# Local attention layers: the mask added by VectorE, query norms in the exponential's scale

## The chip, the cores and the metric

The program runs on all 8 cores of one Trainium2 chip. Batch element b is worked on by cores 2b and 2b+1; in the last part of the program each of the two owns a stretch of 640 token positions. The metric is the device time in microseconds of the slowest core.

## What is computed

The reference chains two blocks on `x` (4 batches, 1024 tokens, width 256). The change touches only the last part, `_L1_ffn_ref`: two layers, each with windowed attention and a gated MLP. Cut to the attention (8 heads of 64, window 128):

```python
h = shift_token(x)
q, k, v = split(h @ wqkv)                    # per head
q = l2norm(q) * q_scale;  k = l2norm(k) * k_scale
q, k = rotary_xpos(q, k)                     # t*cos*s + rotate_half(t)*sin*s   (k: /s)
sim = (q * 8.0) @ [k of previous window, k of this window].T
sim = where(mask, -max, sim)                 # causal, and at most 128 back
x = x + softmax(sim) @ [v previous, v this] @ wo
```

The l2norm divides a row by its length. For q this is one positive number per token and head. It scales a row of `sim` and commutes with the rotation.

## The kernel before

The program is a sequence of stages, each a block in which every engine has its own instruction list, joined by semaphores. The order of the work is written out by hand: `body(i, attend, more)` in `window_stage` (from L1336) holds, for each engine, the calls for window i and window n = i+1 in a fixed order. No planner moves anything. Between two stages all engines meet at a barrier.

`window_stage` runs once per layer, `mlp_stage` after each. The first layer has 6 windows of 128 tokens (`skip=1`: window 0 only provides keys and values for window 1), the second has 5 (`skip=0`: in window 0 only the last 4 rows attend, `FEW`, and only to their own 128 keys). One window with its engines:

- POOL copies the token-shifted input into `gx` (L1413), then for q (x=0) and k (x=1) multiplies by the cosine table into `ta` (L1419) and adds `ta` to `tb` (L1423).
- TensorE (PE): `project_q` (L1435), `project_k` (L1443), `project_v` (L1452), 16, 16 and 4 passes; `squares` (L1458) sums squares over a head with a block matrix, all 128 partitions of a head block getting the same sum; `turn` (L1463) is rotate_half; `scores(i, r)` works on half r of the heads: per parity e first a bf16 matmul with the identity that writes the mask into the bank (L1475), then the products q·k onto it (L1481); `transposes` (L1494), `values` (L1510), `output` (L1522).
- ACT: `square` (L1575), `scaled` (copy with the learned scale, L1580), `roots` (L1584, L1586: Ln, then Exp of minus one half of it, on q and k norms together, 1024 columns, each behind a table load), `exps` (L1599, from PSUM, bias = minus the row maximum, summing), copies (`turned` L1605, attention output L1629, values L1591).
- DVE: `norms` (L1646), `rotated` (L1652, sine table), `finish` (L1659: q = tb·norm·8; L1661: k), `maxima` (L1666, one reduction per bank), `normalise` (L1673, L1675), `turned` (L1682), `add` (L1687).

The value projection and `output` share one PSUM bank, so output waits for the value copy (`s_ve`). SyncE only issues the next layer's weight loads here.

## Time and profile before

| | us |
|---|---|
| median of 3 runs (lowest, highest) | 896.41 (895.81, 900.42) |
| the profiled execution, slowest core | 899.9 |
| its span (core 1), first to last instruction | 898.1 |
| spans of cores 0 to 7 | 887.4, 898.1, 888.0, 892.0, 893.6, 891.3, 893.7, 894.0 |
| busy in the span: PE, PEld, DVE, ACT, POOL | 741.0, 453.5, 445.6, 390.9, 100.4 |
| stretch of the first, second local layer | 556 to 679, 733 to 846 |

Starts of the first scores of each attended window (the mask matmul on TensorE), core 1, in us from the span's start. First layer: 584.24, 602.24, 621.31, 640.37, 659.66. Second layer: 748.20, 766.51, 790.41; the difference of two neighbours is the period of a window. All times are from one execution, on its slowest core. PEld is TensorE's weight load, which overlaps its matmuls; "PEclk" or "clock" is the granted share of TensorE's 2.4 GHz.

### The profile page before, as it was taken

The page shows a single profiled execution, that of the slowest core. Times are in us where ns is not written, and L with a number is a line of the kernel's source. Part 1 is how long each engine was busy: PE and PEld are TensorE (multiplying, and loading weights), DVE is VectorE, ACT ScalarE, POOL GpSimd, SP SyncE. Part 2 cuts the span into 40 slices and gives each one's busy share as a digit, 9 for nine tenths or more (in the row PEclk, how much of TensorE's full clock was granted, in tenths as well). Part 3 has the DMA queues.
Part 4 walks back from the last instruction along what each step waited for, and adds up shares of the span by engine and source line. Part 5 has one row for each costly group of instructions (what it writes and reads, how often), then busy time and mean ns, then how long its engine had stood idle before and what let it go on. Part 6 is the DMA issues. An engine that isn't in the chain of part 4 may idle for free. (4 is left out here: it accounts for less than half of the span.)

```text
span 898.1 us, 12065 instructions; the slowest of 8 cores (887.4 to 898.1 us)
## 1 busy us (share of the span) xinstructions
PE 741.0 (83%) x4160; PEld 453.5 (50%) x4160; DVE 445.6 (50%) x1132; ACT 390.9 (44%) x849; POOL 100.4 (11%) x135
## 2 busy tenths in 40 slices
PE   5956999989758889679977595799986988999587
PEld 2512343433227877665645243466654764666476
DVE  3759777830343545633085554366651324466322
ACT  2410556567432434221232442666653427466441
POOL 1060000020000000000000000533310012242000
PEclk9865899989978999778999888999997998799989
DMA  8470920000400000001000521400000000000000
GB/s 222 162 152 3 196 76 13 8 9 13 139 2 1 2 1 2 0 2 48 0 1 0 175 107 40 160 1 1 2 1 0 1 0 1 1 1 2 0 1 24
DMA packets 25068, 35.24 MB, mean 39 GB/s; under 512 B 5304, under 2 KB 16056, under 8 KB 24880
## 3 DMA queue, kind: packets, MB, share of 16 engines
q1 hardware_dynamic: 25008, 34.47, 13.9%
q8 instruction: 34, 0.56, 0.3%
q14 instruction: 26, 0.21, 0.1%
HBM read 28.18 MB, written 3.70 MB: 35 GB/s over the span
## 5 line engine op out<-in xcount | busy, mean ns | idle before, releaser
L815 ACT ACTIVATE ca_pt<-ca_p_s 128x512 f32<-128x512 f32 (+3 forms) x192 | 79.7, 497 | 77.2 <-PE ca_p_s L689 65.9
L652 PE MATMUL ca_p<-ca_ks,ca_qs 96*128 96x512 bf16 (+3 forms) x152 | 51.0, 361 | 19.0 <-PEq L96 9.0
L833 DVE CUSTOM_DVE_ANT_0 g_Y<-ca_p,g_mqk 128x256 f32<-128x256 f32 (+3 forms) x98 | 45.6, 491 | 20.4 <-PE ca_p L652 12.2
L686 PE MATMUL ca_p_s<-ca_qs,ca_ks 99*128 99x512 bf16 (+3 forms) x192 | 52.1, 341 | 2.3 <-DMA ca_qs<-ca_mt 2.1
L1599 ACT ACTIVATE lo_pr<-lo_p_s,lo_nm 128x256 f32<-128x256 f32 (+1 forms) x80 | 36.0, 463 | 36.2 <-DVE lo_nm L1666 36.2
L652 PEld LDWEIGHTS ca_p<-ca_ks,ca_qs 96*128 96x128 bf16 x152 | 14.3, 100 | 60.2 <-DVE ca_mp L833 22.1
L698 PE MATMUL ca_p_o<-ca_pt,ca_vg 128*32 128x512 f32 (+3 forms) x384 | 42.0, 510 | 0.1
L1666 DVE TENSOR_REDUCE lo_nm<-lo_p_s 128x2 f32<-128x512 f32 (+1 forms) x40 | 24.7, 658 | 32.1 <-PE lo_p_s L1481 32.1
L836 DVE TENSOR_REDUCE ca_mp<-ca_p 128x1 f32<-128x512 f32 x54 | 35.2, 681 | 6.2 <-PE ca_p L652 5.8
L1419 POOL TENSOR_TENSOR lo_ta<-lo_xe,g_tab 128x512 f32<-128x512 f32 x22 | 27.9, 1269 | 73.1 <-ACT lo_xe L1580 71.5
L1423 POOL TENSOR_TENSOR lo_tb<-lo_tb,lo_ta 128x512 f32<-128x512 f32 x22 | 28.8, 1308 | 55.6 <-issue 51.0
L2338 DVE SCALAR_TENSOR_TENSOR ml_hh<-ml_p_a,g_ml_vec,ml_ge 128x320 f32<-128x320 f32 (+1 forms) x24 | 12.4, 518 | 44.4 <-ACT ml_ge L2301 44.4
L1435 PE MATMUL lo_p_q<-lo_gx,g_lo_wq 128*128 128x128 f32 x176 | 26.9, 317 | 8.6 <-POOL lo_gx L1413 8.6
L2301 ACT ACTIVATE ml_ge<-ml_p_g,g_ml_vec 128x320 f32<-128x320 f32 (+1 forms) x24 | 12.1, 503 | 46.5 <-PE ml_p_g L2265 46.5
L1435 PEld LDWEIGHTS lo_p_q<-lo_gx,g_lo_wq 128*128 128x128 f32 x176 | 25.2, 228 | 11.3 <-POOL lo_gx L1413 10.5
L1646 DVE TENSOR_SCALAR lo_n<-lo_p_ss 128x512 f32<-128x512 f32 x22 | 15.1, 688 | 31.6 <-PE lo_p_ss L1458 31.6
L1458 PE MATMUL lo_p_ss<-lo_sq,g_blk 128*128 128x512 f32 x44 | 24.0, 628 | 6.3 <-ACT lo_sq L1575 6.3
L2265 PE MATMUL ml_p_a<-ml_hn,g_ml_w 128*128 128x320 f32 (+1 forms) x96 | 28.7, 423 | 0.6 <-DVE ml_hn L2324 0.6
L686 PEld LDWEIGHTS ca_p_s<-ca_qs,ca_ks 99*128 99x128 bf16 x192 | 19.1, 100 | 19.0 <-ACT ca_pt L815 6.9
L1494 PE MATMUL lo_p_t<-g_ident,lo_pr 128*128 128x128 f32 (+1 forms) x152 | 24.5, 282 | 4.8 <-DVE lo_pt L1682 4.7
L1153 ACT ACTIVATE li_pr<-li_p_s,li_nm 128x128 f32<-128x128 f32 x64 | 22.6, 378 | 12.6 <-DVE li_nm L1273 12.6
L1007 PE MATMUL li_p_q<-li_gx,g_li_wq 128*128 128x128 f32 x128 | 21.4, 322 | 7.7 <-POOL li_gx L985 7.7
(372 smaller groups left out, 1657.9 us busy)
## 6 DMA issues: line engine op xcount, KB each, us to landing
g_ml_w<-in_mlp_w_dram SPq DMA_DIRECT2D x2, 1536.0 KB, 13.7
ca_qs<-part_dram SPq DMA_DIRECT2D x18, 128.0 KB, 5.2
ca_ks<-part_dram SPq DMA_DIRECT2D x18, 128.0 KB, 6.6
g_wmod<-in_wmod_dram SPq DMA_DIRECT2D x1, 1536.0 KB, 13.4
part_dram<-sp_part SPq DMA_DIRECT2D x6, 256.0 KB, 2.6
part_dram<-g_part SPq DMA_DIRECT2D x6, 256.0 KB, 2.5
g_tab<-in_tab_dram SPq DMA_DIRECT2D x1, 1536.0 KB, 12.3
g_ml_w<-in_mlp_w_dram SPq DMA_DIRECT2D x2, 768.0 KB, 14.2
```

What stands on the lines that cost most here:

```text
L652: pe.matmul(bank[:, 0:c1 - c0], qs[r][0:R0, j, t * P:(t + 1) * P], ks[r][0:R0, j, c0:c1], start=True, stop=True).then_inc(s_s1, 1)
L686: ins = pe.matmul(p_s[j][:, c0:512], ks[u][0:R0 + 3, j, kt * P:(kt + 1) * P], qs[u][0:R0 + 3, j, n * 512 + c0:(n + 1) * 512], start=True, ...
L698: pe.matmul(p_o[32 * j:32 * j + 32, c0:512], vg[u][:, kt, j, :], pt[:, st % 2, j, c0:512], start=(kt == 0), stop=(kt == 4 * n + 3), tile_p ...
L815: act.activation(pt[:, st % 2, j, c0:512], p_s[j][:, c0:512], ACT.Exp).then_inc(s_ex, 1)
L833: ins = dve.tensor_tensor_reduce(kept[:, n % 2, 0:c1 - c0], bank[:, 0:c1 - c0], mqk[:, 512 - (c1 - c0):512], 1.0, -3.0e38, ALU.add, ALU.ma ...
L836: ins = dve.tensor_reduce(mp[:, t, c, j:j + 1], bank[:, 0:c1 - c0], AX_X, ALU.max)
L1419: pool.tensor_tensor(halves(ta[:, x]), halves(xe[:, x]), t_, ALU.mult).then_inc(s_a, 1)
L1423: pool.tensor_tensor(tb[:, x, :], tb[:, x, :], ta[:, x, :], ALU.add).then_inc(s_ad, 1)
L1435: ins = pe.matmul(p_q[:, m * WIN:(m + 1) * WIN], wq[:, k, m * P:(m + 1) * P], gx[:, k, :], start=(k == 0), stop=(k == DK - 1))
L1599: act.activation(pr[q, r, e, mi, 0:kw], p_s[e][q, mi * KW:mi * KW + kw], ACT.Exp, bias=nm[q, r, e, mi:mi + 1], accum_out=sm[q, r, e, mi:mi ...
L1666: dve.tensor_reduce(nm[0:nq(i), r, e, :], grid(p_s[e], i), AX_X, ALU.max, negate=True).then_inc(s_mx, 1)
L2265: ins = pe.matmul(pp[m % 2][:, :], w1[:, k, x, m * P:(m + 1) * P], hn[:, k, :], start=(k == 0), stop=(k == DK - 1))
```

## The change

`scores` no longer writes the mask: the products start their banks, and wait for `s_raw` (bank read by DVE) where they waited for the exponentials. `maxima` becomes, per bank, two operations that add the mask (now f32, a table of 9 windows' width) to 256 columns, write the sums to `pr` in SBUF and give the maximum; then, behind a wait on them, one small operation forms minus maximum times inverse norm. `exps` reads and writes `pr` in SBUF, with the inverse norm (times 8) as its scale.

Squares of q are summed the other way round (the squares are the weights, two columns of the block matrix move), so that the norms of 8 heads stand in 8 columns beside the 512 of k; `roots` works on 520 columns. `finish` handles k only, POOL's addition writes q straight to `qt`. Window 0 of the first layer has no q work at all; window 0 of the second layer has it for its 4 rows only.

```diff
+NEG_RAW = -1e24
...
+n2 = s.sb("n2", [P, 2, 512 + HEADS])
...
+def kinds(i):
+    return (0, 1) if i >= skip else (1,)
+
+def units(i):
+    return max(0, 2 * i - skip)
...
+def unit(i, x):
+    return units(i) + (x if i >= skip else 0)
+
+def part(t, i, x):
+    return halves(t)[:, :, WIN - nq(i):WIN] if x == 0 and few(i) else halves(t)
...
+            for x in kinds(i):
+                pool.wait_ge(s_x1, unit(i, x) + 1)
+                pool.wait_ge(s_ad, unit(i, x))
+                pool.tensor_tensor(part(ta[:, x], i, x), part(xe[:, x], i, x), table(i, x, 0), ALU.mult).then_inc(s_a, 1)
+                pool.wait_ge(s_a, unit(i, x) + 1)
+                pool.wait_ge(s_rt, unit(i, x) + 1)
+                if x == 0:
+                    pool.wait_ge(s_sc, NJ * att(i))
+                    own = slice(WIN - nq(i), WIN)
+                    pool.tensor_tensor(qt[:, :, own], part(tb[:, 0], i, 0), part(ta[:, 0], i, 0), ALU.add).then_inc(s_ad, 1)
+                else:
+                    pool.wait_ge(s_ke, i)
+                    pool.tensor_tensor(tb[:, 1, :], tb[:, 1, :], ta[:, 1, :], ALU.add).then_inc(s_ad, 1)
...
     def _(pe):
...
-                    ins = pe.matmul(p_q[:, m * WIN:(m + 1) * WIN], wq[:, k, m * P:(m + 1) * P], gx[:, k, :],
+                    ins = pe.matmul(p_q[:, m * WIN + own:(m + 1) * WIN], wq[:, k, m * P:(m + 1) * P], gx[:, k, own:],
...
         def squares(i, x):
-            pe.wait_ge(s_sq, upto(i, 2, x + 1))
-            pe.wait_ge(s_n, upto(i, 2, x))
-            pe.matmul(p_ss[:, :], g["blk64"][:, :], sq[:, x, :], start=True, stop=True).then_inc(s_ss, 1)
+            pe.wait_ge(s_sq, unit(i, x) + 1)
+            pe.wait_ge(s_n, unit(i, x))
+            if x == 0:
+                for m in range(HM):
+                    ins = pe.matmul(p_ss[0:nq(i), 2 * m:2 * m + 2], sq[:, 0, (m + 1) * WIN - nq(i):(m + 1) * WIN],
+                                    g["blk64"][:, 0:P:DH], start=True, stop=True)
+            else:
+                ins = pe.matmul(p_ss[:, :], g["blk64"][:, :], sq[:, 1, :], start=True, stop=True)
+            ins.then_inc(s_ss, 1)
...
         def scores(i, r):
...
             if r == 0:
-                pe.wait_ge(s_qe, i + 1)
+                pe.wait_ge(s_ad, unit(i, 0) + 1)
...
-            mk = mask[:, 0 if off(i) == 0 else 1 if off(i) == WIN else 2 + slot(i), 0:kw]
             for e in range(2):
-                pe.wait_ge(s_ex, upto(a, NE, ((r - 1) * 2 + e + 1) * MH if r else 0))
-                pe.matmul(grid(p_s[e], i), idb[:, last], mk.rearrange("p (o n) -> p o n", o=1).to_broadcast([P, MH, kw]),
-                          start=True, stop=False)
+                pe.wait_ge(s_raw, upto(a, NE, ((r - 1) * 2 + e + 1) * MH if r else 0))
             for mi in range(MH):
                 m = r * MH + mi
                 for e in range(2):
                     own = slice(64 * e, 64 * e + 64)
-                    ins = pe.matmul(p_s[e][0:nq(i), mi * KW:mi * KW + kw], qt[own, m, last], kt[own, m, 0:nk(i), :], start=False,
-                                    stop=(mi == MH - 1), tile_position=(64 * e, 0))
+                    ins = pe.matmul(p_s[e][0:nq(i), mi * KW:mi * KW + kw], qt[own, m, last], kt[own, m, 0:nk(i), :], start=True,
+                                    stop=True, tile_position=(64 * e, 0))
                     if mi == MH - 1:
                         ins.then_inc(s_sc, 1)
...
-        project_q(0)
-        squares(0, 0)
-        turn(0, 0)
+        if skip == 0:
+            project_q(0)
+            squares(0, 0)
+            turn(0, 0)
...
         def roots(i):
-            act.wait_ge(s_n, 2 * i + 2)
-            act.activation(n2[:, :, :], n2[:, :, :], ACT.Ln, scale=float(2 ** LN_SHIFT)).then_inc(s_rn, 1)
+            act.wait_ge(s_n, units(i + 1))
+            keys, both = n2[:, i % 2, 0:512], n2[:, i % 2, :]
+            pieces = [keys] if i < skip else [keys, root_q(i, 0, HEADS, 1)] if few(i) else [both]
+            for t in pieces:
+                ins = act.activation(t, t, ACT.Ln, scale=float(2 ** LN_SHIFT))
+            ins.then_inc(s_rn, 1)
             act.wait_ge(s_rn, upto(i, 2, 1))
-            act.activation(n2[:, :, :], n2[:, :, :], ACT.Exp, scale=-0.5, bias=g["bias"][:, 1:2]).then_inc(s_rn, 1)
+            for t in pieces:
+                ins = act.activation(t, t, ACT.Exp, scale=-0.5, bias=g["bias"][0:t.shape[0], 1:2])
+            ins.then_inc(s_rn, 1)
...
         def exps(i, r, e):
             j = 2 * r + e
             act.wait_ge(s_mx, upto(att(i), NJ, j + 1))
-            act.wait_ge(s_tr, NJ * att(i))
             q, kw = slice(0, nq(i)), nk(i) * P
             for mi in range(MH):
-                act.activation(pr[q, r, e, mi, 0:kw], p_s[e][q, mi * KW:mi * KW + kw], ACT.Exp,
-                               bias=nm[q, r, e, mi:mi + 1], accum_out=sm[q, r, e, mi:mi + 1]).then_inc(s_ex, 1)
+                act.activation(pr[q, r, e, mi, 0:kw], pr[q, r, e, mi, 0:kw], ACT.Exp, bias=nm[q, r, e, mi:mi + 1],
+                               scale=root_q(i, 2 * (r * MH + mi) + e, 1, 1),
+                               accum_out=sm[q, r, e, mi:mi + 1]).then_inc(s_ex, 1)
...
         def norms(i, x):
-            dve.wait_ge(s_ss, upto(i, 2, x + 1))
-            dve.wait_ge(s_qe if x == 0 else s_ke, i)
-            dve.tensor_scalar(n2[:, x, :], p_ss[:, :], NORM2_MIN, None, ALU.max).then_inc(s_n, 1)
+            dve.wait_ge(s_ss, unit(i, x) + 1)
+            if x == 0:
+                dve.tensor_scalar(root_q(i, 0, HEADS, 1), p_ss[0:nq(i), 0:HEADS], NORM2_MIN, 1.0 / 64.0,
+                                  ALU.max, ALU.mult).then_inc(s_n, 1)
+            else:
+                dve.tensor_scalar(n2[:, i % 2, 0:512], p_ss[:, :], NORM2_MIN, None, ALU.max).then_inc(s_n, 1)
...
-        def finish(i, x):
-            dve.wait_ge(s_ad, upto(i, 2, x + 1))
+            dve.wait_ge(s_ro, unit(i, x) + 1)
+            if x == 0:
+                dve.wait_ge(s_ad, unit(i - 1, 0) + 1 if i > skip else 0)
+            else:
+                dve.wait_ge(s_ke, i)
+            dve.tensor_tensor(part(tb[:, x], i, x), part(p_ro, i, x), table(i, x, 1), ALU.mult).then_inc(s_rt, 1)
+
+        def finish(i):
+            dve.wait_ge(s_ad, unit(i, 1) + 1)
             dve.wait_ge(s_rn, 2 * i + 2)
             dve.wait_ge(s_sc, NJ * att(i))
-            if x == 0:
-                dve.scalar_tensor_tensor(qt[:, :, :], halves(tb[:, 0]), 8.0, halves(n2[:, 0]), ALU.mult, ALU.mult).then_inc(s_qe, 1)
-            else:
-                dve.tensor_tensor(kt[:, :, slot(i), :], halves(tb[:, 1]), halves(n2[:, 1]), ALU.mult).then_inc(s_ke, 1)
+            dve.tensor_tensor(kt[:, :, slot(i), :], halves(tb[:, 1]), halves(n2[:, i % 2, 0:512]), ALU.mult).then_inc(s_ke, 1)
         def maxima(i, r):
+            q, kw = slice(0, nq(i)), nk(i) * P
+            kind = 4 if few(i) else 0 if off(i) == 0 else 1 if off(i) == WIN else 2 + slot(i)
+            mk = mask[q, kind * KW:kind * KW + kw]
             for e in range(2):
-                dve.wait_ge(s_sc, upto(att(i), NJ, 2 * r + e + 1))
-                dve.tensor_reduce(nm[0:nq(i), r, e, :], grid(p_s[e], i), AX_X, ALU.max, negate=True).then_inc(s_mx, 1)
+                j = 2 * r + e
+                dve.wait_ge(s_sc, upto(att(i), NJ, j + 1))
+                if att(i):
+                    dve.wait_ge(s_tr, upto(att(i) - 1, NJ, j + 1))
+                for mi in range(MH):
+                    dve.tensor_tensor_reduce(pr[q, r, e, mi, 0:kw], p_s[e][q, mi * KW:mi * KW + kw], mk, 1.0, -3.0e38,
+                                             ALU.add, ALU.max, mr[q, r, e, mi:mi + 1]).then_inc(s_raw, 1)
+                dve.wait_ge(s_raw, upto(att(i), NE, (j + 1) * MH))
+                dve.scalar_tensor_tensor(nm[q, r, e, :], mr[q, r, e, :], -1.0, root_q(i, 2 * r * MH + e, MH, 2),
+                                         ALU.mult, ALU.mult).then_inc(s_mx, 1)
...
-        for x in range(2):
+        for x in kinds(0):
             norms(0, x)
             rotated(0, x)
-        for x in range(2):
-            finish(0, x)
+        finish(0)
...
-tables = [("mask", [P, 4, 2 * WIN], d["mask"], BF16), ("tab", [P, 4, WIN + OWN], d["tab"]), ("half", [P, 2], d["half"])]
+tables = [("mask", [P, 9 * WIN], d["mask"]), ("tab", [P, 4, WIN + OWN], d["tab"]), ("half", [P, 2], d["half"])]
...
+    c["mask"] = [np.concatenate([first[h]] + [x for m in (((prev1, cur), (prev, cur))[h], (cur, prev), (prev, cur)) for x in m]
+                        + [np.roll(first[h], -PAD, 0)[:, 0:P]], 1).astype(np.float32) for h in range(2)]
```

## Rows read from the trace of the kernel before

**Rows 1.** The head of the page: span, instructions, spans of all cores.

```profile
span 898.1 us, 12065 instructions; the slowest of 8 cores (887.4 to 898.1 us)
```

**Rows 2.** Core 1 by stretch: engines' busy us (instructions), granted clock, DMA share, GB/s.

```profile
515.00:525.00 10.00, 9.63 (x19) 4.36 (x20) 8.27 (x12) 5.23 (x8) 0.00 (x0) 0.82 0.76 281
...
603.00:622.00 19.00, 18.35 (x130) 12.37 (x130) 12.21 (x21) 13.00 (x29) 6.48 (x6) 1.00 0.00 1
...
767.00:787.00 20.00, 19.74 (x106) 14.56 (x106) 9.39 (x19) 10.46 (x25) 3.08 (x3) 0.74 0.00 1
```

**Rows 3.** Timeline of TensorE, one window: start, us, engine, line, operation, output<-inputs.

```profile
622.89 2.05 PE L1522 MATMUL lo_p_v<-lo_os,g_lo_wo 128*128 128x128 f32 x16
...
626.57 0.59 PE L1475 MATMUL lo_p_s<-g_mask,g_idb 128*128 128x512 bf16 x2
...
627.10 1.14 PE L1481 MATMUL lo_p_s<-lo_kt,lo_qt 64*128 64x256 f32 x8
...
638.89 1.09 PE L1510 MATMUL lo_p_o<-lo_pt,lo_v 128*64 128x128 f32 x16
...
641.96 2.05 PE L1522 MATMUL lo_p_v<-lo_os,g_lo_wo 128*128 128x128 f32 x16
```

**Rows 4.** Timeline of ScalarE in the same window.

```profile
631.50 0.60 ACT L1575 ACTIVATE lo_sq<-lo_p_q 128x512 f32<-128x512 f32 x1 [0.57 <-PE lo_p_q L1443]
...
636.84 1.15 ACT L1586 ACTIVATE lo_n<-lo_n,g_bias 128x1024 f32<-128x1024 f32 x1
...
640.06 0.60 ACT L1629 ACTIVATE lo_os<-lo_p_o 128x512 f32<-128x512 f32 x1 [1.58 <-PE lo_p_o L1510]
...
640.55 0.59 ACT L1591 ACTIVATE lo_v<-lo_p_v 128x512 f32<-128x512 f32 x1
```

**Rows 5.** Timeline of VectorE and GpSimd, same window; the first is of window 0.

```profile
570.59 0.69 DVE L1659 SCALAR_TENSOR_TENSOR lo_qt<-lo_tb,lo_n 128x512 f32<-128x512 f32 x1 [2.79 <-ACT lo_n L1586]
...
628.02 1.26 POOL L1419 TENSOR_TENSOR lo_ta<-lo_xe,g_tab 128x512 f32<-128x512 f32 x1 [6.66 <-ACT lo_xe L1580]
...
628.26 1.29 DVE L1666 TENSOR_REDUCE lo_nm<-lo_p_s 128x2 f32<-128x512 f32 x2 [1.25 <-PE lo_p_s L1481]
...
634.99 1.27 POOL L1423 TENSOR_TENSOR lo_tb<-lo_tb,lo_ta 128x512 f32<-128x512 f32 x1 [5.70 <-issue]
...
637.76 1.26 POOL L1423 TENSOR_TENSOR lo_tb<-lo_tb,lo_ta 128x512 f32<-128x512 f32 x1
...
638.08 1.49 DVE L1659 SCALAR_TENSOR_TENSOR lo_qt<-lo_tb,lo_n 128x512 f32<-128x512 f32 x1 [0.75 <-ACT lo_n L1586]
```

**Rows 6.** VectorE: timeline of the causal stage, and the reciprocal's group (busy us, mean ns).

```profile
55.34 0.42 DVE L833 CUSTOM_DVE_ANT_0 g_Y<-ca_p,g_mqk 128x256 f32<-128x256 f32 x1
55.68 0.08 DVE L833 DVE_READ_ACCUMULATOR2_ANT ca_mp<- 128x1 f32 x1
...
L1673 DVE RECIPROCAL lo_sm<-lo_sm 128x2 f32<-128x2 f32 x16 | 2.5, 157 | 0.0
```

**Rows 7.** Groups of instructions on ScalarE by form: busy us, mean ns, idle before.

```profile
L815 ACT ACTIVATE ca_pt<-ca_p_s 128x256 f32<-128x256 f32 x32 | 9.8, 387 | 9.1 <-PE ca_p_s L689 9.1
...
L1599 ACT ACTIVATE lo_pr<-lo_p_s,lo_nm 128x256 f32<-128x256 f32 x32 | 14.8, 476 | 15.1 <-DVE lo_nm L1666 15.1
```

**Rows 8.** Timeline at the starts of both layers and around the slow window.

```profile
556.45 3.49 PE L1435 MATMUL lo_p_q<-lo_gx,g_lo_wq 128*128 128x128 f32 x16 [5.69 <-POOL lo_gx L1413]
...
563.48 1.26 POOL L1423 TENSOR_TENSOR lo_tb<-lo_tb,lo_ta 128x512 f32<-128x512 f32 x1 [0.97 <-POOL lo_ta L1419]
...
569.71 2.05 PE L1435 MATMUL lo_p_q<-lo_gx,g_lo_wq 128*128 128x128 f32 x16 [0.93 <-POOL lo_gx L1413]
...
748.20 0.58 PE L1475 MATMUL lo_p_s<-g_mask,g_idb 128*4 128x256 bf16 x2 [3.20 <-DVE lo_qt L1659]
...
766.51 0.59 PE L1475 MATMUL lo_p_s<-g_mask,g_idb 128*128 128x512 bf16 x2 [1.80 <-issue]
...
790.41 0.59 PE L1475 MATMUL lo_p_s<-g_mask,g_idb 128*128 128x512 bf16 x2 [0.37 <-issue]
```

More of the change, by code:

```diff
@@ L1344, in window_stage @@
         wq, wk, wv, wo, gam = (g[f"{tag}_{n}"] for n in "wq wk wv wo gam".split())
-        mask, idb, tab = (g[n] for n in "mask idb tab".split())
+        mask, tab = (g[n] for n in "mask tab".split())
         gx = s.sb("gx", [P, DK, WIN])
@@ L1393, in nk, with table, root_q @@
             return 1 if few(i) else KW // P
-        def grid(t, i):
-            return t[0:nq(i), :].rearrange("p (m n) -> p m n", m=MH)[:, :, 0:nk(i) * P]
+        def kinds(i):
[6 more added lines that the diff above has]
+            return halves(t)[:, :, WIN - nq(i):WIN] if x == 0 and few(i) else halves(t)
+        def table(i, x, row):
+            first = WIN + off(i) + (WIN - nq(i) if x == 0 else 0)
+            size = nq(i) if x == 0 else WIN
+            return tab[:, 2 * x + row:2 * x + row + 1, first:first + size].to_broadcast([P, HM, size])
+        def root_q(i, h0, n, step):
+            return n2[0:nq(i), i % 2, 512 + h0:512 + h0 + (n - 1) * step + 1:step]
         def across(t, i):
@@ L1439, in project_k @@
                 def project_k(i):
[L1440 removed]
+                    pe.wait_ge(s_gx, i + 1)
+                    pe.wait_ge(s_x1, unit(i, 1))
                     for m in range(HM):
@@ L1455, in squares @@
                 def squares(i, x):
-                    pe.wait_ge(s_sq, upto(i, 2, x + 1))
-                    pe.wait_ge(s_n, upto(i, 2, x))
-                    pe.matmul(p_ss[:, :], g["blk64"][:, :], sq[:, x, :], start=True, stop=True).then_inc(s_ss, 1)
+                    pe.wait_ge(s_sq, unit(i, x) + 1)
[7 more added lines that the diff above has]
+                    ins.then_inc(s_ss, 1)
                 def turn(i, x):
-                    pe.wait_ge(s_x1, upto(i, 2, x + 1))
-                    pe.wait_ge(s_rt, upto(i, 2, x))
-                    pe.matmul(p_ro[:, :], g["rot64"][:, :], xe[:, x, :], start=True, stop=True).then_inc(s_ro, 1)
+                    pe.wait_ge(s_x1, unit(i, x) + 1)
+                    pe.wait_ge(s_rt, unit(i, x))
+                    pe.matmul(part(p_ro, i, x), g["rot64"][:, :], part(xe[:, x], i, x), start=True, stop=True).then_inc(s_ro, 1)
                 def scores(i, r):
@@ L1711, in body @@
                         add(i)
-                for x in range(2):
+                for x in kinds(0):
                     norms(0, x)
                     rotated(0, x)
-                for x in range(2):
-                    finish(0, x)
+                finish(0)
                 if skip == 0:
@@ L2478, in constants @@
     c["blkk"] = (c["blkr"] / fetched_of[(i // RA) % 2][None, :]).astype(np.float32)
-    cur = np.where(i[None, :] > i[:, None], NEG, 0.0)
-    prev = np.where(i[None, :] < i[:, None], NEG, 0.0)
-    none = np.full((P, P), NEG)
-    no_pad = np.where(i[None, :] < PAD, NEG, 0.0)
+    cur = np.where(i[None, :] > i[:, None], NEG_RAW, 0.0)
+    prev = np.where(i[None, :] < i[:, None], NEG_RAW, 0.0)
+    none = np.full((P, P), NEG_RAW)
+    no_pad = np.where(i[None, :] < PAD, NEG_RAW, 0.0)
     cur0 = np.where(i[:, None] >= PAD, np.minimum(cur, no_pad), cur)
     prev1 = np.minimum(prev, no_pad)
-    c["mask"] = [bf(np.stack([np.concatenate(m, 1) for m in (((cur0, none), (cur, prev))[h], ((prev1, cur), (prev, cur))[h],
-                                                             (cur, prev), (prev, cur))], 1)) for h in range(2)]
+    first = [np.concatenate(((cur0, none), (cur, prev))[h], 1) for h in range(2)]
+    c["mask"] = [np.concatenate([first[h]] + [x for m in (((prev1, cur), (prev, cur))[h], (cur, prev), (prev, cur)) for x in m]
+                                + [np.roll(first[h], -PAD, 0)[:, 0:P]], 1).astype(np.float32) for h in range(2)]
     half = np.arange(0, DH, 2, dtype=np.float32)
@@ L2570 @@
     d = dict(t)
-    for name in ("idb", "mkq", "mask"):
+    for name in ("idb", "mkq"):
         d[name] = t[name].bitcast(BF16)
```

39 lines of the change are left out of this document (13 added, 26 removed).

## The prediction

> **What bounds the kernel now.** I read the page's head first: the slowest core's span is 898.1 us, the fastest has 887.4 [rows 1]. The cores run the same program and don't exchange data, so the slowest sets the time. The profiled execution took 899.9 us, 1.8 us more than its span; the median of the three timed runs is 896.41 us. My sum is made on the span and then taken off the median.
>
> The busy time by stretch says where the edits lie: in a whole window of a local layer, 19 us long, TensorE is busy 18.35 us (the first figure; its weight loads are the second), VectorE (DVE) 12.21, ScalarE (ACT) 13.00, GpSimd (POOL) 6.48 [rows 2]. So TensorE looks like the bound, but the timeline shows a loop through all four engines. I cut it at the start of `output` (O). From O=622.89 TensorE runs output, the next window's project_q, mask and scores of the second half, transposes, squares of q, project_k; its end lets ACT square k at 631.50, O+8.61 [rows 3, 4]. From there: squares matmul, norms, Ln, table load, Exp (ends 637.99), then DVE scales q at 638.08, k after it, and scores and output follow; the next O is at 641.96, 10.46 later. 8.61+10.46 = 19.07 us, the period. The DVE operation on q takes 1.49 us, as POOL's addition began 0.3 us ahead of it, and 0.69 us at 570.59 without one [rows 5].
>
> **The change, second part of the loop (square k to the next output, 10.46 us now).** The Ln and Exp shrink from 1024 to 520 columns. An Exp with bias takes 1150 ns on 1024 columns and 476 on 256 [rows 4, 7], 0.88 ns per column, so each loses 0.44 us; the q scaling (1.4 us from its start to that of k's) leaves DVE. With that ACT's Exp would end near +5.6 after square k, which is no longer last. Late next are three others, worked from the same rows [rows 4, 5]:
> - POOL: add q begins 3.49 after square k (634.99), and add k ends 4.03 later (639.02); then k's scaling and two wake-ups, 0.9 (0.69 as at 570.59 and 0.1 each), then scores without mask, 1.06: 9.48.
> - TensorE [rows 3]: the values of the second half start at +7.39 (638.89), 0.88 long, then scores 1.06: 9.33.
> - ACT [rows 4]: output also waits for the value copy, which shares its bank. The copy of the attention output starts 1.17 after the values (640.06), the value copy 0.49 later and takes 0.59, and a wake-up is 0.1: 7.39+1.17+0.49+0.59+0.1 = 9.74.
> The last one ends it: 10.46 becomes 9.74, minus 0.72. POOL's addition now writes q directly; same operation, same length.
>
> **First part (output to square k, 8.61 us now).** TensorE loses the mask matmul: 0.53 us here (626.57 to 627.10) [rows 3]. Squares of q become four matmuls with the squares as weights and two columns; in two passes each that is eight weight loads. Output's sixteen passes and project_q's sixteen fill the 3.68 us from O to the mask, 0.115 each [rows 3], so eight take 0.92, against 0.86 for the two wide passes (0.43 each); below, nothing; above, at half clock, 1.8. I take 0.9. By TensorE alone square k comes at 8.61-0.53+0.04 = 8.12.
> But DVE's maxima grow. A 256-column add-and-maximum runs 0.34 us until its accumulator read starts, which takes 0.08 [rows 6]; two of them, a wait on its own result and a two-element multiplication of 0.17 (a two-element reciprocal is 0.157 [rows 6]) give 0.97 to the first half-maximum, against half of the 1.29, and 1.9 to both, against 1.29 [rows 5]. The new wait stands on DVE with the other pair of maxima behind it, and ACT's exponentials wait for both. Exponentials now read SBUF and have bias and scale per partition: a per-partition bias costs 0.09 (476 against 387 ns at 256 columns [rows 7]). Bounds for the pitch: 0.45 us as now, or 0.57 with another 0.09 and 0.03 for SBUF; I take 0.52.
> Scores start at O+3.68, DVE's maxima 1.17 after (O+4.85). The first pair ends at 5.62. The small multiplication has both operands in SBUF, and POOL's multiplication of q has run since O+5.13 (628.02) and lasts 1.26, to 6.39 [rows 5]. The nearest row is the 1.49 us one above, blocked until POOL ended. No row shows it on two elements; its end is 5.82 unblocked, 6.5 blocked. I take blocked. Then the second pair is at 7.42, the exponentials run 6.55 to 7.59 and 7.59 to 8.63, and square k is at 8.70. Unblocked the exponentials end at 8.1 and TensorE decides, 8.12.
> So the period is 8.70+9.74 = 18.44, rounded 18.4, saving 0.65; unblocked 17.86, saving 1.2.
> The Trainium skill, "SBUF — State Buffer", section "Who interferes with whom", says that a DVE instruction with two SBUF inputs contends with a GpSimd instruction that reads SBUF, whatever its size, for the whole instruction, and one with a single SBUF input doesn't. By that the small multiplication is blocked (18.4) while the add-and-maximum isn't. The 1.49 us agree for 512 columns [rows 5]; for two, no run here shows it yet.
>
> **The layers around it.** First local layer: window 0 attends nothing, so its whole query branch goes. Today project_q starts at 556.45, then follow project_k, k's addition on POOL, the input copy, and project_q of window 1 at 569.71 [rows 8]. Without q, project_k starts at 556.45 and the rest follows as q's did: k's addition is then at the place of the row at 563.48, ending 564.74 [rows 8], copy 0.53, project_q at 565.35: minus 4.36. Window 1: POOL's addition was lengthened by DVE's q scaling (the same lock the other way), minus 0.4, so its scores come 4.75 earlier. First period (18.0 us in the table of starts above): mask and the wait for exponentials go from TensorE (1.7 us), but DVE's chain takes nearly all back (exponentials end at +9.15, was 9.13 for square k); the second part saves 0.43 only, as no output stands there: minus 0.35. Three more periods (19.07, 19.07, 19.29): 0.65+0.65+0.87 = 2.2. The last window hangs on maxima, exponentials and normalisation, where what TensorE gains DVE loses: 0. Layer sum 7.3.
> Second layer: window 0 has four queries. ACT's square and scaling of q shrink from 512 to 16 columns (0.4 us each by the slope above), squares and rotation on TensorE to short passes (0.7): project_k starts 1.5 earlier. Ln and Exp lose 0.44 each but come in two pieces (0.2 more each), and DVE's q scaling goes (0.6): scores come at 745.5 instead of 748.20 [rows 8]: 2.7, plus 0.5 for its mask, 0.5 for the next, 0.44 for POOL's unblocked addition: 4.15. Three periods: 1.95. Sum 6.1.
> The mask table grows from 262 to 590 KB; its load sits in the stage before, whose transfers end by 525 long before the layer's first matmul at 556.45 [rows 2, 8]: hidden; without that cover 0.33 MB at 281 GB/s is 1.2 us.
> Total 7.3+6.1 = 13.4: span 884.7, that execution 886.5, median 896.4-13.4 = **883.0 us**.
>
> **The rivals.**
> A, forecast: small multiplication blocked, 18.4 us windows: 883.0. Own range 880 to 887.
> B, not blocked, 17.86 us windows: six steady ones save 0.55 more and the first period 0.75: 4.0 more, 879.0. With it goes a kinder clock: the 767 to 787 stretch was granted 0.74 [rows 2], and its window took 23.9 us (766.51 to 790.41 [rows 8]) against 19.07. Were that dip gone, up to 4.8 less.
> C, DVE's chain takes most back: pitches of 0.57 and two more blocked multiplications (0.7 each) per window. The seven windows then save nothing and only the removed q work counts, 4.36+4.15: 887.9; against it, DVE's busy 12.21 of 19 [rows 2] leaves room.
> D, slower: the clock. TensorE loses wide bf16 columns, gets two-column matmuls and short waits, and falls to 1.2 GHz (granted 0.5) inside steady windows. The price is the 4.8 us of the window above. The saving is used up at 13.4/4.8 = 2.8, so from three more half-clock windows on; at four, 902. Against it: every steady window now runs at 1.00 with TensorE busy 18.35 of 19, and would be at 17.3 of 18.4.
> The Trainium skill, "TensorE: Matmul & The Clock Gate", Part 1, says that the throttled state is the default and activity releases it; the rows of 0.74 and 1.00 agree that both occur here. By it D is possible in kind.
>
> **How the numbers follow.** A 0.50, B 0.24, C 0.19, D or another loss 0.07 (of it 0.02 within the bound). About 0.5% (4.5 us) is what a measurement of this kernel can tell. Range: from B's 879.0 with part of a dip gone, 877, to C's 887.9 with a microsecond of clock, 889. Faster 0.92, same 0.03, slower 0.05.
>
> **What would show it.** The steady period by the starts of output: 18.4 (A), 17.9 (B), 19 (C). The small DVE multiplication's length beside POOL: about 0.9 or 0.17. ACT's square k waiting for exponentials (A) or for project_k (B). Output waiting for the value copy. First layer's project_q of window 1 some 9 us after the layer's first matmul, not 13.3. I am wrong if the granted clock in steady windows is below 1, or if exponentials pitch above 0.57.

## The result and the profile after

The changed kernel takes 885.6 us (median of 4 executions, 884.48 to 886.3 in the undisturbed ones) against 896.84 us for the kernel before, measured beside it. The ratio is 0.9865, with a 95% interval of 0.9835 to 0.9895: 1.35% faster. The forecast was 883.0 us. Executions in which some cores ran at a lower TensorE clock than the rest are left out of the ratios, and the second group of experiments below met such a clock throughout, so it is read by single stretches of the trace only.

The page of the changed kernel and its table of cores (span, mean granted clock) begin so:

```profile
span 882.6 us, 12192 instructions; the slowest of 8 cores (878.4 to 882.6 us)
...
core 3: 882.4 us, clock 0.903
```

Before, the slowest core stood at 898.1 us [rows 1] and core 3 at 892.0. I compare core 3 with core 3, as the slowest core of before had begun its first local layer 6.3 us later than core 3 (555.87 against 549.62 us), which no edit touches. The table gives the stretches between the starts of GpSimd's input copies, one per window, and the start of the following MLP as the end of the last window. The last window's stretch also holds the work on it before its attention, so it is twice as long.

```
core 3, us               win 0  win 1  win 2  win 3  win 4  last   sum
layer 1, before          13.55  14.18  18.96  19.06  19.06  39.10  123.91
layer 1, after            9.10  13.75  18.12  18.54  18.55  39.45  117.51
layer 2, before          11.82  20.34  21.87  19.06         40.13  113.22
layer 2, after           11.72  16.97  18.31  18.54         42.94  108.48
```

Layer 1 gained 6.4 us and layer 2 4.7 us; what follows layer 2 lost 2.2 (51.1 us from the MLP's start to the end before, 53.3 after), the rest gained 0.7: 9.6 in all on this core. The medians, each of the slowest core, fell by 11.2; the 1.6 more are not in this core's layers and lie most likely in which core is slowest and how late it begins them.

A steady window is 18.54 us long, against 19.07 [rows 3]. First TensorE's timeline in such a window of the changed kernel (core 7; start, duration, engine, line, operation, output<-inputs, the idle time before it and what ended that):

```profile
612.20 2.02 PE L1550 MATMUL lo_p_v<-lo_os,g_lo_wo 128*128 128x128 f32 x16 [0.19 <-ACT lo_v L1626]
614.06 1.95 PE L1459 MATMUL lo_p_q<-lo_gx,g_lo_wq 128*128 128x128 f32 x16
615.94 1.13 PE L1509 MATMUL lo_p_s<-lo_kt,lo_qt 64*128 64x256 f32 x8
...
617.49 0.95 PE L1485 MATMUL lo_p_ss<-g_blk,lo_sq 128*128 128x2 f32 x8
618.31 2.03 PE L1468 MATMUL lo_p_q<-lo_gx,g_lo_wk 128*128 128x128 f32 x16
...
621.60 1.12 PE L1488 MATMUL lo_p_ss<-lo_sq,g_blk 128*128 128x512 f32 x2 [0.75 <-ACT lo_sq L1604]
...
630.74 1.46 PE L1550 MATMUL lo_p_v<-lo_os,g_lo_wo 128*128 128x128 f32 x11 [0.19 <-ACT lo_v L1626]
```

The mask's matmuls are gone (0.53 us at 626.57 in [rows 3]). Output waits 0.19 us for the value copy on ScalarE, as forecast. TensorE finished project_k at about 620.3 and did four transposes, but then waited 0.75 us for the square of k; before, the square waited for project_k [rows 4]. Why the square is late is on VectorE, GpSimd and ScalarE of the same window:

```profile
617.30 1.27 POOL L1437 TENSOR_TENSOR lo_ta<-lo_xe,g_tab 128x512 f32<-128x512 f32 x1 [6.37 <-ACT lo_xe L1609]
...
612.82 0.16 DVE L1713 SCALAR_TENSOR_TENSOR lo_nm<-lo_mr,lo_n 128x2 f32<-128x2 f32 x1
...
617.10 0.42 DVE L1710 CUSTOM_DVE_ANT_0 lo_pr<-lo_p_s,g_mask 128x256 f32<-128x256 f32 x1 [0.71 <-PE lo_p_s L1509]
...
617.91 0.67 DVE L1713 SCALAR_TENSOR_TENSOR lo_nm<-lo_mr,lo_n 128x2 f32<-128x2 f32 x1
...
619.30 0.16 DVE L1713 SCALAR_TENSOR_TENSOR lo_nm<-lo_mr,lo_n 128x2 f32<-128x2 f32 x1
...
618.62 0.60 ACT L1633 ACTIVATE lo_pr<-lo_pr,lo_nm,lo_n 128x256 f32<-128x256 f32 x1 [1.40 <-DVE lo_nm L1713]
...
620.97 0.57 ACT L1604 ACTIVATE lo_sq<-lo_p_q 128x512 f32<-128x512 f32 x1
```

The same two-element multiplication takes 0.16 us alone and 0.67 us at 617.91, until GpSimd's operation has ended (617.30 plus 1.27 is 618.57). The add-and-maximum at 617.10 overlaps that operation and stays at 0.42. The four exponentials start 0.585 us apart, and the square of k follows the last one without a gap, at 8.77 us after output; from there to the next output 9.77 us: 8.77+9.77 = 18.54.

The clock is the other half of the story. Stretches of core 3 (busy us and instruction count by engine, then the granted clock of TensorE):

```profile
767.00:786.00 19.00, 18.05 (x132) 12.81 (x130) 12.04 (x36) 13.22 (x28) 6.53 (x7) 1.00 0.00 1
...
804.00:815.00 11.00, 7.59 (x58) 5.23 (x56) 8.09 (x31) 6.12 (x19) 0.74 (x1) 0.90 0.01 2
815.00:829.00 14.00, 9.86 (x56) 8.12 (x56) 1.56 (x3) 1.65 (x3) 0.00 (x0) 0.50 0.00 0
829.00:838.00 9.00, 4.15 (x8) 2.34 (x8) 1.56 (x4) 4.95 (x6) 0.00 (x0) 0.50 0.01 2
```

Steady windows are granted full speed (2.4 GHz). From 815 us on, in the last window, it is half (1.2 GHz), and stays so into the MLP. Rows of TensorE's timeline there (core 3, the changed kernel, and below it the kernel before at the like places of its last window):

```profile
813.73 1.09 PE L1522 MATMUL lo_p_t<-g_ident,lo_pr 128*128 128x128 f32 x4 [2.74 <-DVE lo_pt L1730]
815.56 1.98 PE L1538 MATMUL lo_p_o<-lo_pt,lo_v 128*64 128x128 f32 x16 [0.73 <-issue]
...
823.99 3.78 PE L1550 MATMUL lo_p_v<-lo_os,g_lo_wo 128*128 128x128 f32 x16 [0.69 <-ACT lo_os L1664]
```

```profile
829.03 0.63 PE L1494 MATMUL lo_p_t<-g_ident,lo_pr 128*128 128x128 f32 x4 [1.48 <-DVE lo_pt L1682]
830.39 1.98 PE L1510 MATMUL lo_p_o<-lo_pt,lo_v 128*64 128x128 f32 x16 [0.73 <-issue]
...
837.48 2.05 PE L1522 MATMUL lo_p_v<-lo_os,g_lo_wo 128*128 128x128 f32 x16 [0.69 <-ACT lo_os L1629]
```

TensorE's wait for VectorE ahead of the second group of transposes was 1.48 us and is 2.74 us, as the masked maxima made VectorE slower and TensorE faster; and the output's matmuls take 3.78 us where they took 2.05. The kernel before lost the clock here as well, but briefly: its first values took 1.98 us too (1.09 at full clock), its output was back at full speed. On core 0, with the same wait of 1.48 us, it lost nothing, and its last window took 38.76 us instead of 40.13.

In the second local layer it is the other way round: before, output's matmuls at 762.58 us took 3.57 us on core 3 (1.95 on core 0, whose clock stayed up in windows 1 and 2, 17.60 and 18.65 us long); after, this dip at the output is gone.

### The profile page after: what moved, and what is told of

It reads as the page before. It is cut to its first block and busy times, and to the rows that moved or that the text cites. A ratio compares the mean times of both kernels' runs of the same rounds, so it can differ in the third digit from the quotient of the medians.

```text
span 882.6 us, 12192 instructions; the slowest of 8 cores (878.4 to 882.6 us)
## 1 busy us (share of the span) xinstructions
PE 722.4 (82%) x4160; PEld 454.1 (51%) x4160; DVE 441.9 (50%) x1279; ACT 389.7 (44%) x849; POOL 92.8 (11%) x133
## 5 line engine op out<-in xcount | busy, mean ns | idle before, releaser
L1633 ACT ACTIVATE lo_pr<-lo_pr,lo_nm,lo_n 128x256 f32<-128x256 f32 (+1 forms) x80 | 46.2, 578 | 28.7 <-DVE lo_nm L1713 28.7
L1710 DVE CUSTOM_DVE_ANT_0 lo_pr<-lo_p_s,g_mask 128x256 f32<-128x256 f32 (+1 forms) x80 | 29.5, 405 | 17.2 <-PE lo_p_s L1509 17.2
L1437 POOL TENSOR_TENSOR lo_ta<-lo_xe,g_tab 128x512 f32<-128x512 f32 (+1 forms) x21 | 25.6, 1218 | 67.1 <-ACT lo_xe L1609 65.8
L1468 PE MATMUL lo_p_q<-lo_gx,g_lo_wk 128*128 128x128 f32 x176 | 25.7, 307 | 5.7 <-POOL lo_gx L1432 5.7
L1522 PEld LDWEIGHTS lo_p_t<-g_ident,lo_pr 128*128 128x128 f32 (+1 forms) x152 | 17.0, 148 | 21.0 <-issue 18.6
L2311 PE MATMUL ml_p_g<-ml_hn,g_ml_w 128*128 128x320 f32 (+1 forms) x96 | 27.8, 413 | 0.0
L1723 DVE TENSOR_TENSOR lo_pr<-lo_pr,lo_sm 128x512 f32<-128x512 f32 (+1 forms) x40 | 26.5, 664 | 1.4
L1468 PEld LDWEIGHTS lo_p_q<-lo_gx,g_lo_wk 128*128 128x128 f32 x176 | 23.7, 216 | 6.3 <-POOL lo_gx L1432 6.3
```

The source lines that it names most:

```text
L1468: ins = pe.matmul(p_k[:, m * WIN:(m + 1) * WIN], wk[:, k, m * P:(m + 1) * P], gx[:, k, :], start=(k == 0), stop=(k == DK - 1))
L1522: ins = pe.transpose(p_t[:, at:at + nq(i)], pr[0:nq(i), r, e, mi, x * P:(x + 1) * P], g["ident"][0:nq(i), 0:nq(i)])
L1633: act.activation(pr[q, r, e, mi, 0:kw], pr[q, r, e, mi, 0:kw], ACT.Exp, bias=nm[q, r, e, mi:mi + 1], scale=root_q(i, 2 * (r * MH + mi) + e ...
L1710: dve.tensor_tensor_reduce(pr[q, r, e, mi, 0:kw], p_s[e][q, mi * KW:mi * KW + kw], mk, 1.0, -3.0e38, ALU.add, ALU.max, mr[q, r, e, mi:mi + ...
L1723: dve.tensor_tensor(pr[q, r, e, :, 0:kw], pr[q, r, e, :, 0:kw], sm[q, r, e, :].rearrange("p (m o) -> p m o", o=1).to_broadcast([nq(i), MH, ...
L2311: ins = pe.matmul(pp[m % 2][:, :], w1[:, k, x, m * P:(m + 1) * P], hn[:, k, :], start=(k == 0), stop=(k == DK - 1))
```

## The experiments

All have eight cores and are compared with the kernel before on their own chip. Ratios are to it; the changed kernel stands at 0.9865.

**Is it the lock?** That is, does the small multiplication wait because GpSimd's operation holds it up? Here it is in a form that reads one SBUF stream:

```
-    dve.scalar_tensor_tensor(nm[q, r, e, :], mr[q, r, e, :], -1.0, root_q(i, 2 * r * MH + e, MH, 2), ...)
+    for mi in range(MH):
+        ins = dve.tensor_scalar(nm[q, r, e, mi:mi + 1], mr[q, r, e, mi:mi + 1],
+                                root_q(i, 2 * (r * MH + mi) + e, 1, 1), -1.0, ALU.mult, ALU.mult)
```

> The changed kernel with its small VectorE multiplication (maximum times root, two SBUF inputs, 0.67 us while GpSimd works, 0.16 us while it does not) replaced by two tensor_scalar instructions, each with one SBUF input and the root as a per-partition operand. Theory (the two-input form is what GpSimd blocks, and it is on the path from output to the square of k): each pair takes about 0.15 us even beside GpSimd, the exponentials start about 0.5 us earlier, output to square of k falls from 8.77 to about 8.3 us, the steady period from 18.54 to 18.1 us, and with six such windows the whole falls by 2 to 3 us from the changed kernel's 884.5. Rival (the 0.67 us is no block but a wait that any instruction at that place has, or another chain decides the square): the period stays within 0.05 us of 18.54.

Measured: 887.07 us, ratio 0.9887 (0.9873 to 0.9902). By the whole time the edit did nothing good; by the trace (core 3) it did what the theory said:

```profile
607.17 2.02 PE L1550 MATMUL lo_p_v<-lo_os,g_lo_wo 128*128 128x128 f32 x16 [0.19 <-ACT lo_v L1626]
...
612.89 0.33 DVE L1714 TENSOR_SCALAR lo_nm<-lo_mr,lo_n 128x1 f32<-128x1 f32 x2
...
616.24 1.13 PE L1488 MATMUL lo_p_ss<-lo_sq,g_blk 128*128 128x512 f32 x2 [0.49 <-ACT lo_sq L1604]
...
625.38 1.80 PE L1550 MATMUL lo_p_v<-lo_os,g_lo_wo 128*128 128x128 f32 x14 [0.19 <-ACT lo_v L1626]
```

Two instructions take 0.33 us where the one took 0.67, the squares' matmul comes 9.07 us after output instead of 9.40, and the period is 18.21 us instead of 18.54, on all eight cores. The lock is shown, and its price is 0.33 us a window. But with the lock gone the period isn't the 17.86 us of the prediction's rival B: the exponentials, 0.585 us apart, still hold up the square of k, which comes at 8.44 us after output and not at 8.12. Four windows became 0.33 or 0.34 us shorter. Where did that go? Into the clock: window 2 of layer 2 became 21.20 us (18.31 in the changed kernel) on all cores, because the output's and the next query projection's matmuls there ran mostly at half speed (3.26 and 3.76 us instead of 1.95 and 2.03), and the last window of layer 1 became 40.0 (43.1 on core 4, which also set the span). These rows are of the experiment and of the changed kernel at the same place of the program:

```profile
746.82 1.13 PE L1509 MATMUL lo_p_s<-lo_kt,lo_qt 64*128 64x256 f32 x8 [1.32 <-POOL lo_tb L1446]
747.88 3.26 PE L1550 MATMUL lo_p_v<-lo_os,g_lo_wo 128*128 128x4 f32 x16
```

```profile
750.29 1.13 PE L1509 MATMUL lo_p_s<-lo_kt,lo_qt 64*128 64x256 f32 x8 [1.32 <-POOL lo_tb L1446]
751.35 1.95 PE L1550 MATMUL lo_p_v<-lo_os,g_lo_wo 128*128 128x4 f32 x16
```

The same wait of 1.32 us stands ahead of both. What TensorE did nearest to the place is alike, yet the granted clock is not. So whether a given gap costs the clock is not read from that gap alone.

**Is the last window slow by its clock or by VectorE's chain?** Extra matmuls of constants where TensorE waits, in the last window of each layer:

```
+    def warm(n, more):
+        if not more:
+            for _ in range(n):
+                pe.matmul(p_ro[:, 0:P], g["rot64"][:, :], g["rot64"][:, :], start=True, stop=True)
     ...
     transposes(i, 0)
+    warm(12, more)      # and 3, 4, 3, 3 ahead of the later waits
```

> The changed kernel with 25 extra 128x128 matrix multiplications of constants into a bank that is free by then, in the last window of each layer alone, where TensorE waits for VectorE or ScalarE (12 ahead of the second group of transposes, where it idles 2.74 us). Theory (the last window is long because TensorE idles more there than before and its clock falls to half): with the granted clock at full speed there, key scaling to the mean of the MLP falls from 20.87 to about 19.3 us in layer 1 and from 24.37 to about 20.5 in layer 2, the output's matmuls of layer 2 from 3.78 to 2.05 us, in all 4 to 6 us less than the changed kernel. Rival (VectorE's and ScalarE's chain sets the length of the last window at either clock): the matmuls become shorter and the window changes by less than 0.5 us. Second rival (the clock falls for another reason than the idle time there, and the extra work comes on top): half clock as now and some 0.5 us more.

Measured: 879.38 us, ratio 0.9813 (0.9798 to 0.9827), 0.5% below the changed kernel's ratio, the two intervals apart by 0.0008. The last windows are 38.10 us in layer 1 (39.45) and 38.08 in layer 2 (42.94) on core 3, within 0.03 on the others. TensorE's timeline and the stretch at the end of layer 2:

```profile
808.83 2.84 PE L1557 MATMUL lo_p_ro<-g_rot 128*128 128x128 f32 x24
811.74 0.63 PE L1522 MATMUL lo_p_t<-g_ident,lo_pr 128*128 128x128 f32 x4
...
818.87 2.04 PE L1550 MATMUL lo_p_v<-lo_os,g_lo_wo 128*128 128x128 f32 x16
```

```profile
812.00:822.00 10.00, 8.73 (x86) 7.71 (x84) 2.37 (x5) 2.21 (x5) 0.00 (x0) 1.00 0.01 2
```

Granted 1.00 where it had been 0.50, output's matmuls 2.04 us instead of 3.78. The first theory holds: half clock cost the changed kernel 1.35 and 4.86 us in the two last windows, and adding work to the idle TensorE takes it back. The part behind layer 2 took 51.6 us instead of 53.3. One stretch went the other way: window 0 of layer 2 took 13.00 us instead of 11.72, its first projection mostly at half clock (2.99 us instead of 1.95). By the medians the whole is 6.2 us shorter, just above the 4 to 6 expected.

The Trainium skill, "TensorE: Matmul & The Clock Gate", Part 1, says that the slow clock is the default and that activity releases it; with 0.50 turned to 1.00 by added matmuls, the trace agrees.

**Which half of the change gives the steady gain?** The mask back on TensorE, scores read from PSUM, the rest of the change kept:

```
+    pe.matmul(grid(p_s[e], i), idb[:, last], mk..., start=True, stop=False)     # in scores
-    dve.tensor_tensor_reduce(pr[...], p_s[e][...], mk, ..., ALU.add, ALU.max, mr[...])
+    dve.tensor_reduce(mr[q, r, e, :], grid(p_s[e], i), AX_X, ALU.max)
-    act.activation(pr[...], pr[...], ACT.Exp, bias=nm[...], scale=root_q(...), ...)
+    act.activation(pr[...], p_s[e][...], ACT.Exp, bias=nm[...], scale=root_q(...), ...)
```

> The changed kernel with the half on the mask undone: TensorE adds the mask to the scores in PSUM, VectorE takes one maximum over PSUM and ScalarE reads the scores from PSUM; the half on the query norms and the dropped projections stay. Theory (the mask half gives the smaller part of the steady window's 0.52 us, since it relieves TensorE, which waits for the others, and adds 0.2 us of VectorE work a group and a slower exponential): period between 18.5 and 18.8 us, time within 3 us of the changed kernel. Rival (the mask half is where the gain is): period 19.06 as before. The exponentials' pitch tells more: 0.585 us if the per-partition scale makes them slow, 0.48 if reading the scores from SBUF does.

Measured: 889.6 us, ratio 0.9926 (0.9913 to 0.994). The period is 18.70 us on all cores: of the 0.52 us the norms' half gives 0.36 and the mask's half 0.16, as the first theory had it; the whole is 4 us above the changed kernel, more than its 3: on core 3 the MLP between the layers is 1.5 us longer (55.46 against 54.01), window 0 of layer 2 1.1 and window 1 1.0. In the MLP the instructions are the same, so there it is the clock; for the windows that is likely, but not shown. On three cores window 2 of layer 2 took 20.34 us at a lower clock. ScalarE's groups by form (busy us, mean ns of one) of this run, of the changed kernel, and of the last run below (constant scale):

```profile
L1640 ACT ACTIVATE lo_pr<-lo_p_s,lo_nm,lo_n 128x256 f32<-128x256 f32 x72 | 39.7, 560 | 32.4 <-DVE lo_nm L1714 32.4
```

```profile
L1633 ACT ACTIVATE lo_pr<-lo_pr,lo_nm,lo_n 128x256 f32<-128x256 f32 x72 | 42.3, 589 | 26.5 <-DVE lo_nm L1713 26.5
```

```profile
L1633 ACT ACTIVATE lo_pr<-lo_pr,lo_nm 128x256 f32<-128x256 f32 x72 | 35.7, 497 | 27.6 <-DVE lo_nm L1713 27.6
```

560 ns from PSUM with a per-partition scale, 589 from SBUF with it, 497 from SBUF with a constant scale, 476 from PSUM with neither [rows 7]. So the scale costs 84 to 92 ns and SBUF 21 to 29.

**What are the dropped projections worth?** The query work of the unattended window 0 of layer 1 done again:

```
-            return (0, 1) if i >= skip else (1,)      # kinds(i)
+            return (0, 1)
-                if skip == 0:
-                    project_q(0) ...
+                project_q(0) ...                      # and the semaphore counts to match
```

> The changed kernel with the query work of the first, unattended window of layer 1 done again (projection, square, scaling, rotation; its result is used by nobody). Theory: the first window's stretch grows from 9.10 us by the 4.36 to 4.45 us that it had lost, and the whole from 884.5 to about 889. Rival (part of it was hidden beside the fetch of the window copies): 2 to 3 us.

Measured: 895.75 us, ratio 0.9994 (0.9985 to 1.0003). Both expectations missed: the work costs 10 us, not 4.5. The first stretch does grow from 9.10 to 13.60, by 4.50 as in the theory, and window 2 even shrinks by 0.28. But the last window of layer 1 is 43.04 us (39.45), the MLP behind it 55.23 (54.01) and window 0 of layer 2 13.00 (11.72). The end of that last window, 17 us of it, first in this run and then in the changed kernel:

```profile
660.00:677.00 17.00, 11.08 (x61) 9.02 (x62) 4.01 (x12) 4.04 (x11) 0.00 (x0) 0.60 0.00 1
```

```profile
649.00:666.00 17.00, 10.16 (x82) 7.83 (x80) 7.79 (x27) 6.36 (x19) 0.00 (x0) 0.90 0.01 1
```

4.50-0.28+3.59+1.22+1.28 = 10.3. The first term is work; the last three are instructions that are the same in both kernels, at another clock. 4.5 us of other work at the layer's start were enough for that. It is not a matter of where the layer begins in the span: that differs from core to core by 5.7 us (545.8 to 551.4), and the last window is 43.04 to 43.06 us on all eight. What exactly decides stays open. Here, too, the whole time alone would have given the dropped work twice its worth.

**The second group.** On its chip the kernel before took 932.06 us, and the four kernels below 922.39, 928.89, 901.85 and 906.01, in this order. In the windows of layer 1 core 3 was granted about 0.81 in the first of them, so that its steady windows there took 20.87 us. No ratio is drawn from this group; it is read in layer 2, on cores granted 1.00.

Extra matmuls at more places, on the changed kernel:

```
+    warm(10 if skip == 0 else 24, p_ro)     # ahead of each layer's first projection
+    warm(10 if i == 0 else 7, p_ss)         # ahead of scores 0 and 1 of layer 2; last windows as above
```

> The changed kernel with extra matrix multiplications of constants at three kinds of place where TensorE waits: the last window of each layer (as in the run before), ahead of the first projection of each layer, and ahead of the first scores of windows 0 and 1 of layer 2. Theory (TensorE's clock falls to half after stretches with much idle time of TensorE): last windows of 38.1 us as in the run with the extra work there alone, the first stretch of layer 2 shorter than its 13.00 us by 1.3 to 2 us, the projection of keys there 2.0 instead of 3.7 us, the first key projection of layer 1 likewise; in all 2 to 4 us below the run with fillers in the last windows alone (879.4). Rival: the entries are bound by copying and scaling, and nothing changes beyond 879.4.

And the same on the kernel before:

> The kernel before with the same extra matrix multiplications at the same places, and nothing of the change. It gives the change its price at an undisturbed clock. Theory (before loses to the half clock in the windows 0 to 2 of layer 2, 20.34 and 21.87 us where 17.6 and 18.7 were had on the core that kept full clock): those stretches come down to 17.6 and 18.7 us on all cores, last windows to 38.8, and the whole to about 884, so that the change is worth 10 to 13 us between the two kernels with fillers. Rival (the dip in layer 2 has another cause than idle time ahead of the first scores): 20.3 and 21.9 us stay.

```
layer 2, us                                win 0  win 1  win 2  win 3  last   sum
changed, with extra matmuls (core 1)       11.74  16.14  18.69  18.53  38.10  103.20
before, with extra matmuls (core 0)        13.48  17.61  18.65  19.06  39.79  108.59
before as it is, core 0                    13.25  17.60  18.65  19.06  38.76  107.32
```

In the changed kernel window 1 falls from 16.97 to 16.14 us on cores with full clock. Window 0 is 11.74 on three cores and 13.35 on another, no less than the 11.72 that the changed kernel had without the extra work. There two things cancel (core 1): project_k falls from 3.66 to 2.03 us, but the added matmuls ahead of the first projection make it start 2.34 us after the copy's start instead of 0.58. So the edit helped ahead of window 1's scores and gained nothing at the entry.

In the kernel before the 20.34 and 21.87 us came down to 17.6 and 18.65 on five cores (on three, window 2 stayed at 20.3): the dip in layer 2 was a matter of clock, mostly as the theory said. Its last window, though, grew from 38.76 to 39.79: the extra work is longer (2.84 us as timed above) than the gap of 1.48 that it fills here. And ahead of layer 1's first projection 24 of them delayed it: 18.64 us on core 3 in the kernel before instead of 13.55. That edit was a mistake at this size, and the expectation of a gain there was wrong. Layer 2 is 5.4 us faster with the change by the first two lines, 4.1 if the third stands for before, whose window 0 was granted 0.87 only; with 11.82 there, as core 3 had it at full clock, it is 2.7, or about 4.5 (an estimate) without the 1.76 us that the added matmuls cost the changed kernel at the entry. The gain in the whole could not be measured, so the forecast of 884 for the kernel before with extra matmuls is untested, as is that of 2 to 4 us for the changed kernel with them.

All edits together, with the output's result in the norms' bank:

```
-        p_k, p_w = p_q, p_v
+        p_k, p_w = p_q, p_ss
 ...    # output(i, more)
-                        pe.wait_ge(s_ve, i + 2)
+                        pe.wait_ge(s_n, units(i + 2))
 ...    # squares(i, 0), in place of the like wait in project_v
+                        pe.wait_ge(s_out, att(i - 1))
```

> The changed kernel with the extra matrix multiplications at all those places, the small multiplication as two tensor_scalar instructions (one SBUF input each), and the output projection's result in the bank of the norms, so that it waits for the norms of the next window instead of the copy of its values. Theory: the first edit keeps the clock at full speed, the second takes the period from 18.54 to 18.2 us, the third lets the output start 0.19 us and more earlier: period 17.8 to 18.1 us, six such windows, in all 3 to 5 us below the kernel with the extra matrix multiplications alone, some 872 us. Rival (GpSimd's or VectorE's chain takes the place of the copy): 18.2 us as without the third edit.

In layer 2 the steady window is 17.98 us on all cores, the last one 37.98. On core 3 two outputs, 17.98 us apart, and the stretch 790 to 805 us, which was granted full clock:

```profile
776.13 1.95 PE L1550 MATMUL lo_p_ss<-lo_os,g_lo_wo 128*128 128x4 f32 x16
...
794.11 2.05 PE L1550 MATMUL lo_p_ss<-lo_os,g_lo_wo 128*128 128x128 f32 x16
...
790.00:805.00 15.00, 14.51 (x107) 10.90 (x105) 10.41 (x38) 10.28 (x26) 4.28 (x5) 1.00 0.00 1
```

18.54 to 18.21 by the lock, 18.21 to 17.98 by the bank: this edit gives 0.23, and the period is at the middle of what was expected. Its sum in layer 2, 102.4 us on core 6, is the shortest of all (103.9 to 104.0 on the others, whose window 0 took 13.3 to 13.4). Whether it beats the 879.4 us of the kernel with extra matmuls in the last windows alone, and reaches the 872 expected, stays open: its whole time belongs to this group.

A constant as the exponentials' scale, so that the query norms are left out of them and the result is another one:

```
-    scale=root_q(i, 2 * (r * MH + mi) + e, 1, 1)
+    scale=0.125
```

> The changed kernel with a constant as the scale of the attention's exponentials, so that the query norms are left out of it (they stay in the maximum). Theory (the per-partition scale is what makes the exponentials 578 to 589 ns instead of 476): they fall to about 480 ns and the period by up to 0.4 us (four of them stand ahead of the square of k). Rival (reading scores from SBUF instead of PSUM is what costs): 580 ns stay.

The exponentials take 497 ns (row above), and the steady window of layer 2 is 18.17 us, 0.37 shorter: four exponentials at 92 ns, which stand ahead of the square of k, are 0.37. The theory holds, the rival falls.

## Why the prediction was right, and where it was not

The time fell into the stated range, and the direction and the mechanism of a steady window came out; one step, the last windows, failed. Step by step:

- **Steady period** 18.54 us (forecast 18.44, rival B 17.86, rival C 19). A's mechanism is the one: the small multiplication is blocked beside GpSimd (forecast to end 6.5 us after output, about 0.9 long; measured 6.38 and 0.67), square k waits for the exponentials (8.77; forecast 8.70), output waits for the value copy (9.77; forecast 9.74). The gain per window was 0.52, not 0.65, mainly by the exponentials' pitch, 0.585 us instead of the 0.52 taken (0.26 us later over four of them, half of it made up by their earlier start). The pitch lies just above the upper bound, 0.57, which the prediction itself had named as a sign of being wrong. The bound's parts were right, 0.09 for the scale and 0.03 for SBUF; to go halfway between the ends was the choice that cost it. Rival B's 17.86 fails by the same term: without the lock the period was 18.21. The Trainium skill, "SBUF — State Buffer", "Who interferes with whom", says that a VectorE instruction with two SBUF inputs contends with a GpSimd instruction that reads SBUF, and one with a single SBUF input, outside the modes that use both ports, does not. 0.67 against 0.33 us agrees.
- **Dropped query work, layer 1**: 4.45 (forecast 4.36), 0.43 for the next (0.4), 0.84 for the first period (0.35) on core 3. But there both kernels were granted 0.91; at 1.00 it was 17.59 us before (core 1) and 17.84 with the query work back, so at full clock this period lost 0.25.
- **Last windows: the step that failed.** It said 0, by arguing that TensorE's gain is VectorE's loss. Durations bear that out at full clock: in the run with extra matmuls the last stretch of layer 1 is 38.10, 1.00 under before's 39.10, against the 0.87 forecast for its first half; in layer 2 it is 38.08 against 38.76. But a longer wait of TensorE is not neutral: it went from 1.48 to 2.74 us, and the clock fell for longer; filled with matmuls, it stayed up. Measured price 1.35 and 4.86 us, and up to 2.2 in what follows layer 2. That the wait's length alone makes the difference is not shown: in layer 1 it was 2.74 us too and cost less. Rival D had the mechanism in steady windows, where it never came; I did not ask it of the last ones.
- **Second layer's entry**: forecast 4.15, of it 2.7 to the first scores. From the copy's start to these it went from 14.68 to 13.39 us, 1.3 only. Project_k ran at half clock, 3.66 us against 1.95 before; with these 1.7 back it would be 3.0. From the first projection to the first scores the run with extra matmuls bears that out: 14.10 us before, 12.82 after, 11.22 there (core 1 each), which is 2.9 less than before. So this price of the work was right, and the clock took half of it.
- **The gain in the clock** that rival B named for window 2 of layer 2 (up to 4.8) came (21.87 to 18.31, of which 0.5 is the period's; window 1 gave 3.4 with the entry's gain), though B's own mechanism did not: the lock was there.
- **Sum.** Layer 1 6.4 (forecast 7.3), layer 2 4.7 (6.1), then 2.2 lost. With window 2 and the last one at full clock, layer 1 would be 122.5 before (17.59 in window 2) and 115.9 after (17.84 there, 38.10 in the last), a gain of 6.7, and layer 2 gained about 4.5 as estimated above. So the work was priced some 2 us too high, in the periods and in the second layer's entry, and the clock made the rest of the difference: it took in the last windows and behind them and gave in layer 2's middle, which partly cancel. Beside that, the median fell by 1.6 us more than this core. The forecast of 883.0 against 885.6 owes its closeness to these two, and that was luck, not reasoning.

## What to carry to other kernels

When an edit moves work from TensorE to another engine, look at where TensorE then waits longer, at the ends of loops above all, and price the clock of what follows; the granted clock by stretch shows it, and a few matmuls of constants there, about as long as the gap, take it back (here 6 us of 885); longer than the gap they cost (1.03 us in the last window of the kernel before). Judge a small edit by the period of its stretch at full clock before the whole time: 0.33 us a window was plain in the trace and invisible in the total, and 4.5 us of work came out as 10. A tiny VectorE operation with two SBUF inputs beside GpSimd is worth rewriting with one of them as a per-partition operand.
